# Softmax attention of a fused transformer kernel: the products of probabilities and values on 32x32 tiles of TensorE, and a pipeline one body shorter

**Profile.** How to read it: one execution, slowest core, us unless ns; L and a number is a source line. 1 busy time by engine, 2 the same in 40 slices (tenths; PEclk the granted TensorE clock), 3 DMA queues, 4 the chain that set the end, 5 groups by cost and what they waited for, 6 DMA issues and landing times.

```text
span 615.2 us, 18556 instructions
## 1 busy us (share of the span) xinstructions
PE 577.1 (94%) x5660; PEld 502.4 (82%) x5660; DVE 451.5 (73%) x2195; ACT 419.2 (68%) x1066; POOL 364.2 (59%) x524
## 2 busy tenths in 40 slices
PE   8999999996999979999998999999989998999993
PEld 5889999973788759999995878888768876899992
DVE  2676778965788977999973555555568887898994
ACT  3577787988889647788854355445488964777881
POOL 4456668999066674788862222232205777477886
PEclk8999999998999988999999999999999999999998
DMA  5872000113144472433214000000014445233320
GB/s 138 243 275 72 2 10 18 36 36 113 43 124 143 142 245 71 122 102 94 74 47 116 11 27 19 19 19 27 28 39 124 142 135 162 65 97 90 97 78 25
DMA packets 59486, 53.36 MB, mean 87 GB/s; under 512 B 9372, under 2 KB 53829, under 8 KB 59069
## 3 DMA queue, kind: packets, MB, share of 16 engines
q1 hardware_dynamic: 52442, 35.67, 21.1%
q0 software_dynamic: 5568, 12.96, 6.2%
q10 hardware_dynamic: 1378, 3.55, 1.5%
HBM read 30.81 MB, written 19.83 MB: 82 GB/s over the span
## 4 chain that ended last, share of the span: by engine, by line
PE 63%; DVE 11%; POOL 9%; issue 8%; ACT 3%; DMA 3%; DVEq 1%; ACTq 1%; POOLq 0%; SPq 0%
POOL x_dram L1552 5%; PE wide L1798 5%; PE bank L1782 5%; PE wide L1767 5%; PE wide L653 4%; PE bank L1604 4%; PE wide L1276 2%; PE bank L1247 2%; PE wide L697 2%; PE bank L706 2%; PE wide L1277 2%; POOL rstd L1545 2%; PE wide L1615 2%; PE wide L670 2%; PE wide L1303 2%
## 5 line engine op out<-in xcount | busy, mean ns | idle before, releaser
L1604 PE MATMUL bank<-zt,late 128*128 128x128 f32 x624 | 86.5, 281 | 2.7 <-DVE room_f L1673 2.6
L1505 POOL DMA_INDIRECT sorted_dram<-rows_e,pos x64 | 64.1, 1001 | 32.2 <-issue 31.3
L1604 PEld LDWEIGHTS bank<-zt,late 128*128 128x128 f32 x624 | 78.5, 196 | 4.5 <-DVE room_f L1673 4.1
L1748 POOL TENSOR_TENSOR rstd<-var_m,half_neg 128x4 f32<-128x4 f32 (+1 forms) x20 | 17.7, 887 | 93.7 <-DVE var_m L1892 93.7
L1545 POOL TENSOR_TENSOR rstd<-var_e,half_neg 128x1 f32<-128x1 f32 x78 | 53.9, 691 | 19.1 <-DVE var_e L1682 17.0
L1615 PE MATMUL wide<-late,room_f 128*128 128x128 f32 x416 | 55.1, 275 | 0.0
L1630 ACT ACTIVATE late<-we 128x512 f32 x80 | 50.4, 631 | 6.2 <-issue 2.3
L1615 PEld LDWEIGHTS wide<-late,room_f 128*128 128x128 f32 x416 | 50.6, 192 | 0.4 <-issue 0.4
L1552 POOL DMA_INDIRECT out<-xout,dest x39 | 40.2, 1031 | 12.4 <-issue 11.9
L1498 POOL TENSOR_TENSOR rstd<-var_m,half_neg 128x2 f32<-128x2 f32 x32 | 23.0, 719 | 39.3 <-DVE var_m L1395 38.3
L1552 POOL DMA_INDIRECT x_dram<-xout,dest x39 | 40.1, 1029 | 9.0 <-issue 9.0
(11 more groups left out here) (332 smaller groups left out, 1781.7 us busy)
## 6 DMA issues: line engine op xcount, KB each, us to landing
rows_e<-sorted_dram SPq DMA_DIRECT2D x78, 128.5 KB, 2.1
we<-L_ffn_W SPq DMA_DIRECT2D x16, 256.0 KB
early<-late SPq DMA_DIRECT2D x128, 32.0 KB
rows_e<-y_dram SPq DMA_DIRECT2D x32, 128.0 KB
sorted_dram<-L_attn_a_x ACTq DMA_DIRECT2D x2, 1028.0 KB
y_dram<-grams SPq DMA_DIRECT2D x16, 128.0 KB, 1.8
y_dram<-att_t SPq DMA_DIRECT2D x16, 128.0 KB, 1.8
xa<-x_dram SPq DMA_DIRECT2D x3, 640.0 KB, 6.4
```

The lines of the kernel that those rows point to most:

```text
L1505: nc.gpsimd.indirect_dma_start(sorted_dram[n][:, :], bass.IndirectOffsetOnAxis(ap=pos[:, p % 3, t:t + 1], axis=0), pay[:, p % PAYS, t, :], ...
L1604: last = nc.tensor.matmul(to[:, (m % 2) * P:(m % 2 + 1) * P], we_t[:, c1, m * P:(m + 1) * P], zt[:, c1, 0, 0:P], start=True, stop=True)
```

**Timings so far.**

- time, median of 3 (lowest to highest): 618.63 us (617.87 to 619.53)
- the profiled execution, and its span: 616.96 us, 615.2 us
- mean granted TensorE clock: 0.981 of full
- PE busy: 577.1 us (94%)
- DVE busy: 451.5 us (73%)
- ACT busy: 419.2 us (68%)
- POOL busy: 364.2 us (59%)
- PE in the window 170 to 180, 190 to 200, 210 to 220 us (of 10 each): 10.00, 10.00, 9.19 us
- DVE in the same: 8.39, 8.63, 9.05 us
- ACT in the same: 9.08, 9.23, 4.49 us

**Computes.**

```python
def _mha(x, Wqkv, bqkv, Wo, bo):          # D = 128, H = 4, hd = 32
    qkv = x @ Wqkv.T + bqkv
    q, k, v = jnp.split(qkv, 3, axis=-1)  # to_heads: (S, B, D) -> (B, H, S, hd)
    scores = jnp.einsum('bhqd,bhkd->bhqk', q, k) * (1.0 / np.sqrt(hd))
    att = jax.nn.softmax(scores, axis=-1)
    o = jnp.einsum('bhqk,bhkd->bhqd', att, v)
    return o.transpose(2, 0, 1, 3).reshape(S, B, D) @ Wo.T + bo
y = _layer_norm(x + _mha(x, ...), g1, be1)
z = _layer_norm(y + _moe(y, ...), g2, be2)     # idx = argmax(y @ Wg.T), one of 8 experts
```

**Change tried.**

`AV` takes its probabilities from the transposes `p_c` directly. The 8 matmuls of a pair (128 partitions deep, 32 wide, 128 columns) become 32 matmuls (32 deep, 32 wide, 32 columns), and block `j` of the four row groups writes its own PSUM bank, so that `AV` is spread over banks 4 to 7, columns 288 to 352 of each. The tile `p_t`, its clearing on GpSimd and on VectorE, and the four DMAs a pair that filled it are gone. `AV`, the output projection and what follows run one body earlier; the pipelines are one body shorter. The scores have one bank instead of two. As `AV` shares banks with the output projection and the rank, waits are added. On ScalarE the payload rows move from the end of the body to behind the exponential.

```diff
-            VR, QB, KB, WO, AV, RB = (bank[k] for k in (0, 1, 2, 4, 5, 7))
-            SB = bank[3], bank[6]
+            QB, VR, KB, SB, WO, RB = bank[0], bank[1][:, 0:256], bank[2][:, 0:256], bank[3], bank[4], bank[7]
+            AV = wide[:, :].rearrange("p (j n) -> p j n", j=4)[:, :, 288:352]
...
 # sync: for each pair
-                    sp.wait_ge(g["p_c"], o + i + 1)
-                    after(sp, g["att"], o + i - 2)
-                    for q in range(4):
-                        rows_q = slice(32 * q, 32 * q + 32)
-                        sp.dma_start(p_t[rows_q, c, q, :, :], p_c[rows_q, c, :].rearrange("p (g k) -> p g k", k=32))\
-                            .then_inc(p_in[c], 16)
...
 # tensor
-                    if has(7):
+                    if has(6):
...
                         pe.wait_ge(g["hot"], o + p + 1)
-                        after(pe, g["placed"], o + p)
+                        pe.wait_ge(g["att_t"], o + min(i - 3, PAIRS))
...
-                    if has(5):
-                        p = i - 5
+                    if has(4):
+                        p = i - 4
                         pe.wait_ge(g["att_t"], o + p + 1)
...
-                        after(pe, g["centred"], o + p - 1)
+                        after(pe, g["centred"], o + p)
...
-                    if has(4):
-                        p, c = i - 4, (i - 4) % 3
-                        pe.wait_ge(p_in[c], uses(p, 3, 64))
+                    if has(3):
+                        p, c = i - 3, (i - 3) % 3
+                        pe.wait_ge(g["p_c"], o + p + 1)
                         pe.wait_ge(g["v"], o + p + 1)
+                        if has(6):
+                            pe.wait_ge(g["placed"], o + i - 5)
+                        if has(4):
+                            pe.wait_ge(g["wo_kept"], o + i - 3)
                         after(pe, g["att_t"], o + p)
+                        blocks = p_c[:, c, :].rearrange("p (g s q) -> p g s q", g=2 * HM, s=2)
                         for t in range(2):
                             for h in range(HM):
-                                last = nc.tensor.matmul(AV[DM * h:DM * (h + 1), t * P:(t + 1) * P],
-                                                        v_m[:, p % 6, t, DM * h:DM * (h + 1)], p_t[:, c, :, 4 * t + 2 * (h // 2):4 * t + 2 * (h // 2) + 2,
-                                                            16 * (h % 2):16 * (h % 2) + 16],
-                                                        start=True, stop=True)
+                                for j in range(4):
+                                    keys = slice(32 * j, 32 * j + 32)
+                                    last = nc.tensor.matmul(AV[DM * h:DM * (h + 1), j, 32 * t:32 * t + 32],
+                                                            v_m[keys, p % 6, t, DM * h:DM * (h + 1)],
+                                                            blocks[keys, 4 * t + 2 * (h // 2):4 * t + 2 * (h // 2) + 2, h % 2, :],
+                                                            start=True, stop=True)
...
-                pipeline(pe, PAIRS, 8, 1, body, PAIRS)
+                pipeline(pe, PAIRS, 7, 1, body, PAIRS)
...
 # scalar: order in a body
-                    att_t, exp, q_x, v_m, rows_w, k_x, payload rows
+                    att_t, exp, payload rows, q_x, v_m, rows_w, k_x
-                        nc.scalar.activation(att_t[:, p % 3, :], AV[:, 0:256], ACT.Copy).then_inc(g["att_t"], 1)
+                        nc.scalar.activation(att_t[:, p % 3, :].rearrange("p (t j q) -> p j t q", t=2, j=4),
+                                             AV.rearrange("p j (t q) -> p j t q", t=2), ACT.Copy).then_inc(g["att_t"], 1)
...
-                pipeline(act, PAIRS, 8, 1, body, PAIRS)
+                pipeline(act, PAIRS, 7, 1, body, PAIRS)
...
 # vector: has(11), has(12), has(13) become has(10), has(11), has(12)
-                pipeline(dve, PAIRS, 14, 1, body, PAIRS)
+                pipeline(dve, PAIRS, 13, 1, body, PAIRS)
```

More of the change, by code:

```diff
@@ L248, in build @@
         hid, = parts(hid_f, (2, FC, 2 * P))
-        k_x, _, p_t = parts(early, (3, 2, 2 * P), (3, 2, 2 * P), (3, 4, 2 * HM, 32))
+        k_x, = parts(early, (3, 2, 2 * P))
         _, q_x, p_c, s16, v_m = parts(late, (2 * P,), (3, 16, 2, 16), (3, 2 * P), (3, 2 * HM, 16), (6, 2, P))
@@ L405, in build @@
         hat_kept = sem("hat_kept")
-        k_cleared, p_cleared = sem("k_cleared"), sem("p_cleared")
+        k_cleared = sem("k_cleared")
         guarded = sem("guarded")
@@ L1010, in _ @@
                 times_row(y_out[0][:, p % 3, :, :], xout[:, p % 4, :, :], b2f, ALU.add).then_inc(g["y3"], 1)
-            pool.wait_ge(hat_kept, N_A + 4)
-            nc.gpsimd.memset(p_t[:, :, :, :], 0.0).then_inc(p_cleared, 1)
             pool.wait_ge(z_turned, PAIRS)
@@ L1051, in build @@
         y_in = [sem(f"m_y_in{k}") for k in range(PAYS)]
-        p_in = [sem(f"m_p_in{k}") for k in range(3)]
         sorted_ = [sem(f"m_sorted{k}") for k in range(PAYS)]
@@ L1056, in build @@
         LAST = (PAIRS - 1) % 3
-        def clear_p(dve):
-            nc.vector.memset(p_t[:, :, :, :], 0.0).then_inc(p_cleared, 1)
         def own_half(c):
@@ L1188, in attention_block, with scores @@
             o = n * PAIRS
-            VR, QB, KB, WO, AV, RB = (bank[k] for k in (0, 1, 2, 4, 5, 7))
-            SB = bank[3], bank[6]
+            QB, VR, KB, SB, WO, RB = bank[0], bank[1][:, 0:256], bank[2][:, 0:256], bank[3], bank[4], bank[7]
+            AV = wide[:, :].rearrange("p (j n) -> p j n", j=4)[:, :, 288:352]
             WOW = D + E
-            def scores(p):
-                return SB[p % 2][:, 0:2 * HM * 16].rearrange("p (g k) -> p g k", k=16)
+            def scores():
+                return SB[:, 0:2 * HM * 16].rearrange("p (g k) -> p g k", k=16)
             def rows(p):
@@ L1220, in load_y @@
                     sp.dma_start(pay[:, p % PAYS, :, D:2 * D], y_rows[:, 2 * p:2 * p + 2, :]).then_inc(y_in[p % PAYS], 16)
[L1221 to L1224, removed]
-                    sp.wait_ge(g["p_c"], o + i + 1)
-                    after(sp, g["att"], o + i - 2)
-                    for q in range(4):
-                        rows_q = slice(32 * q, 32 * q + 32)
-                        sp.dma_start(p_t[rows_q, c, q, :, :], p_c[rows_q, c, :].rearrange("p (g k) -> p g k", k=32))\
-                            .then_inc(p_in[c], 16)
[L1231 to L1234, removed]
+                if n == 0:
+                    sp.wait_ge(hat_kept, N_A + HATS_RAMP)
+                for p in range(PAIRS):
                     load_y(p)
@@ L1253, in body @@
                         last.then_inc(g["vv"], 1)
-                    if has(7):
[L1255 to L1259, removed]
+                    if has(6):
+                        p, c = i - 6, (i - 6) % 3
+                        if i == PAIRS + 5:
+                            spin(pe, bank[5], 2)
+                        elif i == PAIRS + 4:
+                            spin(pe, bank[5], 3 if n else 1)
                         elif i > PAIRS and n:
-                            spin(pe, KB, 2)
+                            spin(pe, bank[2], 2)
                         pe.wait_ge(g["hot"], o + p + 1)
-                        after(pe, g["placed"], o + p)
+                        pe.wait_ge(g["att_t"], o + min(i - 3, PAIRS))
                         if p == K_SEEN:
@@ L1280, in body @@
                         after(pe, g["k"], o + i)
-                        nc.tensor.matmul(KB[:, 0:256], wf_qkv[:, D:2 * D], turned_rows(n, 2 * i, 2), start=True,
+                        nc.tensor.matmul(KB, wf_qkv[:, D:2 * D], turned_rows(n, 2 * i, 2), start=True,
                                          stop=True).then_inc(g["kk"], 1)
@@ L1286, in body @@
                         pe.wait_ge(g["k"], o + p + 1)
-                        after(pe, g["centred"], o + p - 1)
-                        groups = scores(p).rearrange("p (t a h) k -> p t h a k", t=2, h=2)
+                        after(pe, g["centred"], o + p)
+                        groups = scores().rearrange("p (t a h) k -> p t h a k", t=2, h=2)
                         for t in range(2):
@@ L1314, in _ @@
                 pe.wait_ge(z_kept, (n + 1) * PAIRS)
-                pipeline(pe, PAIRS, 8, 1, body, PAIRS)
-                pe.wait_ge(g["centred"], o + PAIRS)
+                pipeline(pe, PAIRS, 7, 1, body, PAIRS)
                 nc.tensor.matmul(bank[6][:, 0:E], ones[:, :], gone[:, LAST, 1, :], start=True, stop=False)
@@ L1324, in body @@
                 def body(i, s, has, lap):
-                    if has(6):
-                        p = i - 6
+                    if has(5):
+                        p = i - 5
                         act.wait_ge(g["att"], o + p + 1)
+                        if n == 1 and p < 3:
+                            act.wait_ge(y_stored[p], 2 * stores(p))
                         after(act, g["wo"], o + p - 2)
```

(60 more changed lines are left out.)

**Effect.** The kernel now needs 7.4% more time.

The changed kernel takes 665.57 us (median of 4, 664.29 to 666.98); the kernel before took 619.08 us beside it. The ratio is 1.0738, with a 95% interval of 1.0694 to 1.0781: slower by 46 us. The profiled execution has a span of 662.5 us against 615.2 us, and a mean granted TensorE clock of 0.961 against 0.981.

What follows compares the result with a forecast made beforehand. TensorE alone was taken to bound the attention block while scores are made, VectorE and GpSimd after. 3.4 - 1.8 + 0.3 = 1.9 us a block, 3.8 for two, gave about 622.4 us; predicted 621.5, range 612.5 to 630.

Steps and rivals of the forecast that it cites:

- dearer products of probabilities and values: TensorE's part of the attention block: 64 small records take 0.72 us, 0.24 more a pair, 3.4 us more a block.
- a term that it had put at 0.3 us a block: Products wait for the projection's copy, rank for the products' copy, ScalarE over 90% busy: 0.3 us a block added.
- case for the other side: TensorE's weight loads and matmuls overlap across row groups, 64 records take no longer than 16: 615.0 us; faster given 0.32.
- The lag: Shorter pipeline saves one 3.6 us closing body, less 1.8 us moved into TensorE's part: gains 1.8 us a block.

**Why the prediction was wrong.**

The forecast was 621.5 us (612.5 to 630), slower by a little; the time is 665.57 us. The direction was right, the size was not. The direction was luck in the main: what the forecast held against the kernel, dearer products of probabilities and values, left no loss that can be measured, and the loss came from a term that it had put at 0.3 us a block. (Its case for the other side, 615.0 us, leaves out that 0.3 us; with it the case comes to 615.6 us.)

**The main cause.** The change moves ScalarE's payload rows (two activations a pair that norm the rows to be scattered) from the end of its body (one step of the software pipeline over the 16 pairs) to behind the exponential, ahead of the copies of queries, values and projection. A payload row needs `shift`, which VectorE makes in the middle of the same body, after it has read the rank (the place of each routed token) from TensorE. ScalarE took its instructions in the order of its program: in one body TensorE had the queries ready at 186.19 us, and their copy started at 188.61 us, behind the payload rows. ScalarE stood idle 65.0 us in all, and held up the copies that TensorE needed for the scores and, through the projection's copy, for the products. The body became a loop through three engines of 5.42 to 5.46 us where TensorE alone had set 3.97 us. With the payload rows put back at the end the kernel took 629.82 us; moved alone in the kernel before, they made it 654.65 us (one execution) against 619.43; left early but taken from the pair before, so that `shift` was ready, they gave 622.00 us.

**The step that failed** is the one on ScalarE: "ScalarE is busy over 90% of a body, so this loop may cost a little; I add 0.3 us a block." It named the new waits at the shared PSUM banks and left out the moved payload rows, and it took a busy share for the risk. The share said nothing of order. These lines of the kernel before show the exponential, `shift` and the payload rows of one body:

```profile
189.47 0.30 ACT L1333 ACTIVATE late<-late 128x128 f32<-128x128 f32 x1
...
190.66 0.15 DVE L1431 SCALAR_TENSOR_TENSOR shift<-mvs,rstd 128x2 f32<-128x2 f32 x1
...
192.18 0.88 ACT L1369 ACTIVATE rows_e<-rows_w,shift,rstd 128x128 f32<-128x128 f32 x2
```

Placed behind the exponential, which ended at 189.77 us, the payload rows would have stood about 1 us before `shift` was there: this could be read ahead of the run. In place of 0.3 us a block the runs show about 18 us (35.8 us for the two blocks when the payload rows go back, 35.2 us when they alone are moved).

**The products' cost** was sized well: "I take 0.72, or 0.24 more a pair"; the chain shows 0.68 us where the loop is absent, 0.20 more than 0.48. That is 64 records at about 11 ns of the chain each, against 30 ns for the 16 of before and 12 ns for those of the scores. The Trainium skill, TensorE: Matmul & The Clock Gate, Part 3 (packing small matmuls), says that small tiles in different row groups overlap, at some 4 ns of issue for each tile; the overlap is there (64 records of 204 ns on average lie within 0.75 us), but the records here, each with its weight load, take 11 ns each of the chain.

**But it did not lengthen the body** as forecast (3.4 us more a block). With the wait gone the body took 3.96 us, against 3.97 us for the body that the forecast had read and 3.91 us for five bodies of before on average, since the rank's two products cost 0.35 us instead of 0.40 to 0.58. Only where the payload rows stood in front of the copy of the products that the rank now waits for was the body 4.30 us.

**The lag**, the pipeline's one body less, was to gain 1.8 us a block: 3.6 us in the closing, which is what follows the last scores, less 1.8 us of work moved ahead of them. With the wait gone the part up to the last scores grew by 2.2 and 2.0 us, and the closing fell by 2.4 us in the second block and by nothing in the first (20.70 for 20.66 us). There the products wait for the projection's copy (0.69 us, twice), and one closing stretch ran at a granted clock of 0.83. With the payload rows at the end of the body the first closing ran at full clock and took 18.78 us, 1.9 less than before. So the closing's gain was 1.9 to 2.4 us and not 3.6, and the lag gave about nothing. The DMAs that went had held TensorE up for 0.2 us in all, and nothing was expected of them. The kernel whose payload rows were those of the pair before came out at 1.0038 times before (0.9996 to 1.0079): of all that the change does besides moving the payload rows, small tiles, shared banks, shorter pipeline, VectorE's changed order and the DMAs, no gain can be measured.

**A lower clock** is the other part of the loss. The two attention blocks, from the first scores to the last rank, took 146.7 us before, 193.6 us changed (46.9 more), and 148.6 us with the payload rows of the pair before. With matmuls that nobody reads in TensorE's idle stretches they took 186.1 us: they ran at full granted clock nearly throughout, 7.5 us faster, with the body unchanged. The total time fell by 4.9 us only, inside overlapping intervals, so this share is shown in the blocks of the trace and not by the times. The other 37.5 us, from 186.1 to 148.6, come of the wait.

With the payload rows put back the two blocks still take 7.0 us more than before. Up to the last scores that kernel takes 59.05 us in each block, 5.9 and 5.3 us more than before; 3.7 and 3.3 us of it are absent with the payload rows of the pair before, where the rank is not late. Its closings are 1.9 and 2.4 us shorter than before. Still open is what the waits at the shared banks cost in the closing; no run took the shared banks away.

**What to carry to other kernels.**

In a software pipeline each engine's body is a list in order, so when an instruction is moved up, ask when its input is made, by which engine, in the same body or an earlier one, and what now stands behind its wait. If the input comes from the same body and what stands behind feeds the engine that made it, the body closes into a loop across engines, and its length is the sum around the loop and no longer the busiest engine's work. Taking the moved step from one iteration earlier removes the wait and keeps the order, at the price of one more body on that engine.

**What the runs showed of the hardware.**

- 64 f32 records (32 matmuls) on 32x32 tiles with 32 columns take 0.68 us of the chain, about 11 ns each; 32 records of 128-deep, 32-wide tiles with 32 columns take 0.39 us, 12 ns each. For records this short, a quarter of the array's depth brought a step hardly shorter.
- In the changed kernel's blocks, where TensorE idled some 1.4 us in each body, the granted clock fell in single stretches (0.66 in 190 to 194 us, 0.50 in 235 to 239 us), and matmuls so slowed made the body 6.41 us once. With the idle time filled it stayed at 1.00 in the same parts of the block. The same idling did not always bring it down: in the second block every 10 us window from 480 to 540 us had 1.00. The 0.50 is TensorE's lower level, 1.2 GHz against 2.4 GHz: the same four records of the closing (L483) took 3.58 us on the chain there, against 1.93 us before. The 0.66 is a mean over stretches at either level.
